# A recommender tower: five table fields picked by one-hot matmul and 21 gathered, in place of six and 20

## The chip, the cores and the metric

The kernel runs on one core of one Trainium2 chip. The metric is the device time of one execution in microseconds (us); lower is better. The engines are PE (TensorE, matmul), DVE (VectorE), ACT (ScalarE), POOL (GpSimd) and SP (SyncE, which issues DMAs here). Each runs its own list of instructions in order and waits on semaphores that the others raise.

## The reference

26 embedding tables of 1,000 to 125,000 rows of 32 floats are looked up for 2,048 samples; two layers of products between fields follow, their sums over the 32 places, and a small tower of three dense layers.

```python
def _cin_layer(x_prev, x0, W, b):
    return jnp.einsum('bik,bjk,hij->bhk', x_prev, x0, W) + b[None, :, None]
e = jnp.stack([tbl_0[ids[:, 0]], ..., tbl_25[ids[:, 25]]], axis=1)
x1 = _cin_layer(e, e, W1, b1)
x2 = _cin_layer(x1, e, W2, b2)
z = jnp.sum(jnp.concatenate([x1, x2], axis=1), axis=-1)
h = jnp.concatenate([z, dense_ctx], axis=1)
h = jnp.maximum(h @ W_top1 + b_top1, 0.0)
h = jnp.maximum(h @ W_top2 + b_top2, 0.0)
y = h @ W_top3
```

Fields 20, 23, 24 and 25 have tables of 1,250 rows, fields 2 and 10 of 1,000.

## The kernel before

The samples are cut into 16 tiles of 128. The fields are reordered (`ORDER`, L15): first 20 "cold" fields, then six "hot" ones (`HOT`, L14). The order is the same for tables, ids and weights, so it changes no sum.

**Cold fields.** POOL issues one indirect DMA per cold field and tile (L368 to L372). Each fetches one row of 32 floats for 128 samples into `gathered`, a ring of five tiles; a tile's slot is free once the transpositions of the tile five before are done (L367). The first 13 fields of a tile count on one semaphore, the other 7 on a second.

**Hot fields.** In the prologue the six small tables are loaded (`hot_n`, 125 partitions, L303) and cut by DVE into three bf16 parts in `hot_table` (L420 to L426: three casts and two subtractions). The ids are cast to f16, stored to memory (L335) and spread from there to 125 partitions per tile (`ids_b`, `spread_ids`, L309). Per tile, DVE writes `one_hot` with ten compares (`one_hots`, L494), PE multiplies it with `hot_table` into `ps_s` (`pick_rows`, L822), one matmul per field and chunk of 125 table rows, in two rounds (`ROUNDS`, L20), and DVE adds the three parts and places the rows behind the gathered ones (`place_rows`, L505).

```python
for c in range(HOT_CHUNKS):                       # one_hots
    last = nc.vector.tensor_scalar(one_hot[0:HOT_P, c, :, :], ids_b[t % 2][:, :, 0:P],
                                   row_no[:, c:c + 1], None, ALU.is_equal)
for jj, j in enumerate(ROUNDS[i]):                # pick_rows
    chunks = HOT_CHUNKS_OF[j]
    for c in range(chunks):
        last = nc.tensor.matmul(ps_s[:, jj * PARTS * DIM:(jj + 1) * PARTS * DIM],
                                one_hot[0:HOT_P, c, j, :], ...)
```

A row of `ids_b` is 130 long of which 128 are read; `one_hot` is dense.

**What follows per tile.** DVE transposes each half of 13 fields (`transposed`, L514; the second half waits for both placed rounds and all gathers of the tile), and multiplies the fields of each half among themselves into `prod` (`products`, L531). ACT copies the transposed tile into a block layout `bd` (`diagonal`, L654, four copies per tile). PE multiplies `prod` with `bd` (`triples`, L807, eight groups of 16 matmuls per tile), ACT evicts each group into `tt` (`triples_out`, L666), SP rearranges 14 pieces of it by DMA (`move_gx`, L316), and PE sums the terms (`z2_part`, L835; `z1_part`, L846) and runs the dense tower (`top1` to `top3`).

**The order** is written out by hand. Before the loop: weights are folded on PE, ACT and DVE (L794 to L805, L440 to L492), tiles 0 and 1 run with single waits. PE's loop (L924 to L946) interleaves, in step s, the triples of tile s, the picks of tile s+1 (first round behind the first group, second round behind the third), the sums of tile s-1 and the tower of tile s-2. DVE's loop (L600 to L613) does in step s the second half of tile s's products, then places and transposes tile s+1, writes the one-hots of tile s+2, and then the first half of the products of tile s+1. PE starts the picks of tile 0 only after all base evictions by ACT (L805).

Of the kernel before, what the change touches and what calls it, by code (L numbers as in the profile page):

```python
# [10 lines left out]
M1, M2 = HID1 // P, HID2 // P  # L11


HOT = [20, 23, 24, 25, 2, 10]  # L14
ORDER = [f for f in range(FIELDS) if f not in HOT] + HOT  # L15
HOTS = len(HOT)
COLD = FIELDS - HOTS
HOT_P, HOT_CHUNKS = 125, 10
HOT_CHUNKS_OF = [10, 10, 10, 10, 8, 8]
ROUNDS = [range(0, 3), range(3, 6)]  # L20
PARTS = 3
FIRST_HOT = 0

# [91 lines left out]
def wait(engine, sem, count):  # L115
    if count > 0:
        engine.wait_ge(sem, count)


def build(nc, ap, tables, out):  # L120
# [3 lines left out]
    with ctx:  # L124
# [158 lines left out]
        def hot_count(t):  # L283
            return t - FIRST_HOT + 1
# [90 lines left out]
        def _(dve):  # L375
# [129 lines left out]
            def place_rows(t, i):  # L505
                dve.wait_ge(rows_picked[i], hot_count(t))
                fields = ROUNDS[i]
                nf = len(fields)
# [276 lines left out]
        def _(pe):  # L785
# [36 lines left out]
            def pick_rows(t, i):  # L822
                pe.wait_ge(one_hot_ready, hot_count(t))

                wait(pe, rows_placed[1 - i], hot_count(t) - (1 - i))
                for jj, j in enumerate(ROUNDS[i]):
                    chunks = HOT_CHUNKS_OF[j]
                    for c in range(chunks):
# [216 lines left out]
def laid_out(inputs):  # L1045
# [10 lines left out]
    def second(codes):  # L1056
# [5 lines left out]
        "idx": ids[:, :, order].transpose(1, 0, 2),  # L1062
        "hot_ids": ids[:, :, HOT].transpose(0, 2, 1).reshape(TILES, HOTS * P),
        "dense": inputs["dense_ctx"].reshape(TILES, P, DENSE).transpose(1, 0, 2),
# [6 lines left out]
    hot = np.zeros((HOT_P, HOTS, HOT_CHUNKS, DIM), np.float32)  # L1071
    for j, f in enumerate(HOT):
        chunks = HOT_CHUNKS_OF[j]
        hot[:, j, 0:chunks] = inputs[f"tbl_{f}"].reshape(chunks, HOT_P, DIM).transpose(1, 0, 2)
# [26 lines left out]
```

## Time and profile before

| | us |
|---|---|
| median of 3 runs (lowest, highest) | 509.66 (507.93, 509.76) |
| the profiled execution | 510.5 |
| its span, first to last instruction | 508.7 |
| PE busy in the span | 462.6 |
| ACT, DVE, POOL busy | 361.0, 322.7, 319.9 |

The page gives each engine's busy time, the span in 40 slices, the chain of work that ended last and the costliest groups of instructions; the trace behind it answers by stretch of time, by line and by wait. Starts are counted from the first instruction. Bound to a stage, not to the whole span, the shares say which engine sets the pace: before about 118 us the kernel is in its prologue and its first two tiles, from there to about 488 us in the loop.

### The profile page before, as it was taken

How to read it: one execution, taken by the hardware profiler on the slowest of the kernel's cores; microseconds unless marked ns; L12 is line 12 of the kernel's file. 1: busy time of each engine (PE TensorE's matmuls, PEld its weight loads, DVE VectorE, ACT ScalarE, POOL GpSimd, SP SyncE). 2: the span in 40 equal slices, each digit the busy share in tenths (PEclk: the TensorE clock that was granted, in tenths of full speed). 3: DMA queues.
4: the chain of work that ended last, by engine and by line, in shares of the span. 5: the costliest groups of instructions: out<-in, count | busy, mean ns of one | idle time of the engine just before them, and what ended most of it. 6: DMA issues, size and time to landing. Idle time of an engine off the chain costs nothing.

```text
span 508.7 us, 12722 instructions
## 1 busy us (share of the span) xinstructions
PE 462.6 (91%) x4705; PEld 444.8 (87%) x4705; DVE 322.7 (63%) x1451; ACT 361.0 (71%) x889; POOL 319.9 (63%) x327
## 2 busy tenths in 40 slices
PE   2862856887999999999999999999999999999998
PEld 2532756787999999999999999999999999999997
DVE  5289979378776757575757575758585858564000
ACT  5573675754786869696969696877777887879643
POOL 5787887777777777777777777777777770000000
PEclk9796796897999999999999999999999999999999
DMA  8621000332111121212121111111111110000000
GB/s 282 152 50 31 11 11 13 77 72 35 15 18 32 20 34 17 35 17 34 17 35 15 34 17 30 23 23 28 22 31 20 31 19 6 8 3 6 4 6 3
DMA packets 29728, 17.03 MB, mean 33 GB/s; under 512 B 20277, under 2 KB 28645, under 8 KB 29666
## 3 DMA queue, kind: packets, MB, share of 16 engines
q0 software_dynamic: 10240, 5.26, 8.3%
q1 hardware_dynamic: 18994, 9.77, 7.4%
q10 hardware_dynamic: 432, 1.18, 0.8%
q8 instruction: 37, 0.61, 0.5%
q14 instruction: 25, 0.20, 0.1%
HBM read 14.77 MB, written 0.03 MB: 29 GB/s over the span
## 4 chain that ended last, share of the span: by engine, by line
PE 81%; ACT 3%; issue 1%; DVE 0%
PE ps_t L816 36%; PE ps_z L843 20%; PE ps_s L829 7%; PE ps L878 5%; PE ps L868 3%; PE ps L869 3%; PE ps L885 2%; ACT bd L620 1%; PE ps_z L853 1%; ACT tt L620 1%; PE ps L866 1%; PE ps_z L851 1%; PE ps_z L910 1%; PE ps L910 0%; PE ps_t L962 0%
## 5 line engine op out<-in xcount | busy, mean ns | idle before, releaser
L369 POOL DMA_INDIRECT gathered<-in_tbl,idx_all x320 | 319.1, 997 | 100.0 <-issue 97.2
L620 ACT ACTIVATE tt<-ps_t 32x96 f32<-32x96 f32 (+4 forms) x588 | 231.4, 393 | 93.6 <-PE ps_t L816 85.1
L816 PE MATMUL ps_t<-bd,prod 128*109 128x108 f32 (+1 forms) x2048 | 219.3, 264 | 23.2 <-issue 13.5
L816 PEld LDWEIGHTS ps_t<-bd,prod 128*109 128x109 f32 (+1 forms) x2048 | 208.7, 174 | 27.3 <-issue 26.7
L843 PE MATMUL ps_z<-tt,cw 128*128 128x128 f32 x928 | 118.1, 277 | 0.7 <-ACT late L693 0.7
L843 PEld LDWEIGHTS ps_z<-tt,cw 128*128 128x128 f32 x928 | 109.7, 192 | 1.1 <-issue 1.1
L551 DVE TENSOR_TENSOR prod<-et,ps_e 128x16 f32<-128x16 f32 (+3 forms) x832 | 94.3, 189 | 0.0
L557 DVE TENSOR_TENSOR prod<-et,ps_e 128x256 f32<-128x256 f32 (+2 forms) x192 | 81.7, 480 | 1.1
L620 ACT ACTIVATE bd<-et 32x864 f32<-32x864 f32 x64 | 60.1, 940 | 11.3 <-DVE et L522 9.9
L510 DVE TENSOR_REDUCE gathered<-ps_s 128x96 f32<-128x288 f32 x32 | 14.4, 451 | 84.2 <-PE ps_s L829 76.5
L501 DVE TENSOR_SCALAR one_hot<-ids_b,row_no 125x768 bf16<-125x768 f16 x160 | 53.7, 408 | 0.0
L829 PE MATMUL ps_s<-hot_table,one_hot 125*128 125x96 bf16 x896 | 45.5, 211 | 3.1 <-DVE one_hot L501 2.4
L829 PEld LDWEIGHTS ps_s<-hot_table,one_hot 125*128 125x128 bf16 x896 | 43.5, 101 | 3.8 <-issue 3.8
L545 DVE COPY prod<-et 128x208 f32<-128x208 f32 x32 | 9.6, 299 | 40.4 <-PE ps_t L816 40.4
L522 DVE STREAM_TRANSPOSE et<-gathered 128x416 f32<-128x416 f32 x32 | 31.7, 992 | 2.9 <-DVE gathered L510 2.4
L878 PE MATMUL ps<-late 128*128 128x128 f32 x240 | 29.5, 276 | 0.0
L878 PEld LDWEIGHTS ps<-late 128*128 128x128 f32 x240 | 28.0, 192 | 0.0
L868 PE MATMUL ps<-late 128*128 128x128 f32 x120 | 26.3, 301 | 0.0
L701 ACT ACTIVATE late<-ps,small 128x128 f32<-128x128 f32 x60 | 17.1, 368 | 12.3 <-PE ps L869 12.3
L541 DVE COPY ps_e<-et 128x208 f32<-128x208 f32 x64 | 23.6, 369 | 0.1
L869 PE MATMUL ps<-late 128*128 128x128 f32 x120 | 23.2, 275 | 0.0
L868 PEld LDWEIGHTS ps<-late 128*128 128x128 f32 x120 | 18.2, 192 | 0.5
(122 smaller groups left out, 238.7 us busy)
## 6 DMA issues: line engine op xcount, KB each, us to landing
gathered<-in_tbl,idx_all POOLq DMA_INDIRECT x320
ids_b<-hot_ids SPq DMA_DIRECT2D x16, 187.5 KB
late<-tt SPq DMA_DIRECT2D x144, 6.5 KB
bd<-in_w2t SPq DMA_DIRECT2D x2, 832.0 KB, 18.1
late<-in_wt ACTq DMA_DIRECT2D x2, 512.0 KB
tt<-in_hot SPq DMA_DIRECT2D x1, 937.5 KB
gathered<-in_wa SPq DMA_DIRECT2D x1, 840.0 KB, 6.4
tt<-in_wb SPq DMA_DIRECT2D x1, 840.0 KB, 9.2
```

The source lines that it names most:

```text
L369: pool.indirect_dma_start(out=gathered[:, b, f * DIM:(f + 1) * DIM], out_offset=None, in_=tables[f], in_offset=bass.IndirectOffsetOnAxis(a ...
L501: last = nc.vector.tensor_scalar(one_hot[0:HOT_P, c, :, :], ids_b[t % 2][:, :, 0:P], row_no[:, c:c + 1], None, ALU.is_equal)
L522: nc.vector.transpose(et[p][:, :, AT_HALF[n]:AT_HALF[n] + HALF].rearrange("p r f -> p f r"), gathered[:, b, n * HALF * DIM:(n + 1) * HALF ...
L551: return nc.vector.tensor_tensor(prod[h][:, :, at:at + count], e[:, :, f0 + p0:f0 + q + 1], e_ps[:, :, f0 + q:f0 + q + 1].broadcast_to([P, ...
L557: nc.vector.tensor_tensor(prod[h][:, :, at:at + ny * nx].rearrange("p r (y x) -> p r y x", x=nx), e[:, :, f0 + p0:f0 + p1].unsqueeze(2).br ...
L620: return nc.scalar.activation(dst, src, ACT.Copy)
L816: last = nc.tensor.matmul(ps_t[n][0:ROWS[n], j * RW:j * RW + QUADS * COLS], prod[h][:, r - h * HR, BASE[n]:BASE[n] + ROWS[n]], bd[p][:, r, ...
L829: last = nc.tensor.matmul(ps_s[:, jj * PARTS * DIM:(jj + 1) * PARTS * DIM], one_hot[0:HOT_P, c, j, :], hot_table[:, j, c, :, :].rearrange( ...
L843: nc.tensor.matmul(z2_ps, cw[:, i, :], tt[p][:, pieces[i][1], :], start=(i == 0), stop=(i == N_PIECES - 1))
L868: nc.tensor.matmul(ps_1[:, cols], wt1[:, 0, cols], z[:, 0, :], start=False, stop=False)
L869: last = nc.tensor.matmul(ps_1[:, cols], wt1[:, 1, cols], z[:, 1, :], start=False, stop=True)
L878: last = nc.tensor.matmul(ps_2[:, m * P:(m + 1) * P], wt2[:, c, m * P:(m + 1) * P], h1[:, c, :], start=(c == 0), stop=(c == M1 - 1))
```

## The change

Field 25 leaves the hot fields and becomes the last of the cold ones. Hot are five fields (three with ten chunks, two with eight), the second pick round has two fields, and 21 fields are gathered per tile. All shapes with `HOTS` shrink from six to five; the second half of a tile holds 8 gathered and 5 placed fields. Nothing else changes.

```diff
-HOT = [20, 23, 24, 25, 2, 10]
+HOT = [20, 23, 24, 2, 10]
 ORDER = [f for f in range(FIELDS) if f not in HOT] + HOT
 HOTS = len(HOT)
 COLD = FIELDS - HOTS
 HOT_P, HOT_CHUNKS = 125, 10
-HOT_CHUNKS_OF = [10, 10, 10, 10, 8, 8]
-ROUNDS = [range(0, 3), range(3, 6)]
+HOT_CHUNKS_OF = [10, 10, 10, 8, 8]
+ROUNDS = [range(0, 3), range(3, 5)]
```

## Rows read from the trace of the kernel before

**Rows 1.** The page, part 1 and 2: busy time of PE; granted clock in 40 slices.

```profile
PE 462.6 (91%) x4705; PEld 444.8 (87%) x4705; DVE 322.7 (63%) x1451; ACT 361.0 (71%) x889; POOL 319.9 (63%) x327
PEclk9796796897999999999999999999999999999999
```

**Rows 2.** Stretches of the loop: length; busy PE, PEld, DVE, ACT, POOL; clock, DMA share, GB/s.

```profile
164.48:190.95 26.48, 26.48 (x291) 26.04 (x290) 17.92 (x82) 20.67 (x50) 20.08 (x22) 1.00 0.16 26
426.48:452.95 26.48, 26.48 (x291) 26.04 (x289) 17.01 (x84) 20.66 (x50) 0.00 (x0) 1.00 0.02 5
```

**Rows 3.** The chain that ended last, in the loop: start, us, what.

```profile
127.88 1.53 PE ps_t L816 x16
129.41 1.11 PE ps_s L829 x26
148.43 1.28 PE ps_s L829 x30
```

**Rows 4.** Waits of DVE by releaser: us in total, times, longest.

```profile
DVE gathered L510 <- PE ps_s L829: 76.5, 16, 5.8
DVE prod L545 <- PE ps_t L816: 40.4, 14, 5.1
```

**Rows 5.** Timeline of DVE, prologue: start, us, line, operation, idle before.

```profile
26.82 1.16 DVE L422 CAST hot_table<-tt 125x1920 bf16<-125x1920 f32 x1 [7.48 <-DMA tt<-in_hot]
28.01 2.16 DVE L425 TENSOR_TENSOR tt<-tt,hot_table 125x1920 f32<-125x1920 f32 x1
35.97 3.07 DVE L501 TENSOR_SCALAR one_hot<-ids_b,row_no 125x768 bf16<-125x768 f16 x9
```

**Rows 6.** One stretch of the prologue, columns as in rows 2.

```profile
24.00:27.00 3.00, 1.89 (x7) 0.88 (x5) 0.18 (x1) 2.58 (x19) 2.09 (x4) 1.00 0.31 83
```

**Rows 7.** Timeline of PE, prologue.

```profile
28.72 2.06 PE L803 MATMUL ps_t<-gathered,bd 128*128 128x356 f32 x6 [2.84 <-DMA bd<-in_w2t]
39.18 1.44 PE L829 MATMUL ps_s<-hot_table,one_hot 125*128 125x96 bf16 x30 [2.40 <-DVE one_hot L501]
```

**Rows 8.** Timeline of ACT, prologue: the last base eviction.

```profile
37.25 0.22 ACT L620 ACTIVATE uv_mem<-ps 128x36 f32<-128x36 f32 x1
```

**Rows 9.** Timeline of SP's queue, prologue: the first spread of the ids.

```profile
30.88 66.65 SPq L312 DMA_DIRECT2D ids_b<-hot_ids  x4
```

**Rows 10.** Groups by form: columns as in the page's part 5, DVE.

```profile
L501 DVE TENSOR_SCALAR one_hot<-ids_b,row_no 125x768 bf16<-125x768 f16 x160 | 53.7, 408 | 0.0
L422 DVE CAST hot_table<-tt 125x1920 bf16<-125x1920 f32 x3 | 3.5, 1160 | 7.5 <-DMA tt<-in_hot 7.5
L414 DVE CAST wt1d<-prod 48x512 bf16<-48x512 f32 x2 | 0.9, 428 | 0.0
```

**Rows 11.** Timeline of DVE ahead of the loop.

```profile
106.56 0.46 DVE L510 TENSOR_REDUCE gathered<-ps_s 128x96 f32<-128x288 f32 x1 [3.56 <-PE ps_s L829]
108.05 3.32 DVE L501 TENSOR_SCALAR one_hot<-ids_b,row_no 125x768 bf16<-125x768 f16 x10
115.93 1.47 DVE L551 TENSOR_TENSOR prod<-et,ps_e 128x16 f32<-128x16 f32 x13
```

**Rows 12.** The chain that ended last, where the loop begins.

```profile
117.50 3.24 PE ps_t L816 x16
```

**Rows 13.** Timeline of POOL: first and last gather.

```profile
4.31 1.19 POOL L369 DMA_INDIRECT gathered<-in_tbl,idx_all  x1 [2.75 <-DMA idx_all<-in_idx]
419.65 0.94 POOL L369 DMA_INDIRECT gathered<-in_tbl,idx_all  x1 [0.30 <-issue]
```

**Rows 14.** Timeline of DVE: the last tile's second transposition.

```profile
448.93 1.00 DVE L522 STREAM_TRANSPOSE et<-gathered 128x416 f32<-128x416 f32 x1 [0.20 <-DVE gathered L510]
```

**Rows 15.** Timeline of ACT: first and last block copy of the last tile.

```profile
452.74 0.93 ACT L620 ACTIVATE bd<-et 32x864 f32<-32x864 f32 x1
463.03 0.92 ACT L620 ACTIVATE bd<-et 32x864 f32<-32x864 f32 x1
```

**Rows 16.** Timeline of PE: the last tile's first triples.

```profile
464.46 3.17 PE L816 MATMUL ps_t<-bd,prod 128*109 128x108 f32 x32
```

## The prediction

> **What bounds the kernel now.** I read the page's busy times first: PE leads with 462.6 of 508.7 us, and its clock is granted in full from about 127 us on [rows 1]. An average over stages proves nothing, so the stretches of the loop come next: one period is 26.48 us, and PE is busy for all 26.48 of it, early and late in the loop, while ACT has 20.7, DVE 17 to 18 and POOL 20.1 us of work in the same time [rows 2]. The chain of waits says the same: in the loop it runs along PE alone, and the picks stand in it as links, 30 matmuls in 1.28 us and 26 in 1.11 us [rows 3]. DVE waits for PE and not the other way: 16 times, 76.5 us in all, for a finished pick, and 14 times, 40.4 us, for triples [rows 4]. So in the loop a matmul that goes is worth its time on PE. Ahead of the loop it is different. DVE stands idle 7.48 us until the hot tables have landed, then builds the three parts, then the compares of tile 0 [rows 5], and PE's first pick waits 2.40 us for the last of those compares [rows 7]. There the chain is DMA, DVE, PE.
>
> **The change part by part.**
>
> *Picks on PE.* The second round falls from 26 to 16 matmuls per tile. Between the rounds of 30 and 26 lie four matmuls and 0.17 us [rows 3], 0.043 us each; ten are 0.43 us. The 13 picks made in the loop (tiles 3 to 15) are on the chain: 13 x 0.43 = 5.6 us. What PE does next needs evictions that ACT has made well before, since ACT has 5.8 us to spare in a period [rows 2], so no wait takes the place of these. The second pick of tile 2 is also in the way: DVE waits 3.56 us for it just before the loop [rows 11], so 0.43 us more. Those of tiles 0 and 1 lie beside longer work of DVE: nothing.
>
> *Hot tables.* 125 x 1920 floats are 960,000 bytes, after the change 800,000. While DVE waits for them the DMA engines are busy 0.31 of the time, five engines of sixteen, at 83 GB/s together [rows 6]. The 160,000 bytes are 1.9 us at that rate; if all sixteen engines carried them at the same rate each, 0.6 us. I take 1.5, nearer the upper end, because five is what the row shows. The second half of the folded weights stands behind the hot tables on SP's queue, and PE waits for it at 28.72 us [rows 7], so the base matmuls and ACT's evictions, which end at 37.47 us [rows 8], move forward with it; so do the ids.
>
> *The three parts.* Casts of 512 and 1920 columns take 428 and 1160 ns [rows 10]: 0.52 ns per column and 0.16 us fixed. A subtraction takes 2.16 us for 1920 [rows 5], 1.04 ns per column at that fixed part. With 320 columns fewer: 3 x 0.17 + 2 x 0.33 = 1.2 us, all on the chain.
>
> *The compares* are the uncertain part. Ten of 768 columns take 3.32 us [rows 11], 0.33 us from one to the next. At the casts' 0.52 ns per column 768 columns alone would take 0.40, so the compare is quicker per column than the casts. If its slope is half of theirs, 0.26, it has 0.13 us fixed. With 640 columns at that slope a compare takes 0.30 us, ten are 0.4 us shorter. With 640 at the casts' slope it takes 0.46, ten are 1.3 us longer. No row shows five runs of 128. Six runs fall into two equal halves and five don't, and a rate that no other row of DVE reaches is what I expect to be lost with that; I take +1.3 and keep -0.4 for the range. In the loop it is hidden either way: DVE stands 3 to 5.8 us at a time for PE [rows 4]. It counts where DVE is on the chain, twice: the compares of tile 0 ahead of the first pick [rows 5, 7], and those of tile 3, which stand between the transposition of tile 2 and the products (last at 115.93 to 117.40) for which PE begins the loop at 117.50 [rows 11, 12].
>
> The compare's rows show 768 columns in 0.33 us, 0.43 ns each with the fixed part in it, quicker than the casts [rows 10, 11]. The Trainium skill (VectorE: DVE Perf Modes, What auto-detection actually checks) says that one source and a destination use both ports only if their outermost counts are both even or equal, and take four 16-bit elements per cycle only then. By it the change goes from 6 runs against one run of 768 to 5 against one of 640, odd and not equal, and falls to two per cycle, which speaks against the change; the rows of before fit its first half, and none shows the second. By the rule the compares cost some 1.3 us more where they are exposed, without it nothing.
>
> *Reductions* in `place_rows`, second round: 288 columns become 192, at most 0.15 us of 0.46 [rows 11]; taken at nothing.
>
> *The spread of the ids* has five rows instead of six. It is issued at 30.88 us [rows 9], behind the same DMAs as the hot tables, and the compares followed from 35.6 without a wait [rows 5], so it needs at most 4.7 us. Moved forward by 1.5 it lands by 34.1 at the latest; DVE would be there at 33.0: 0 to 1.1 us of wait, taken at nothing since it is shorter.
>
> *One gather more per tile.* POOL's 320 gathers run from 4.31 to 420.6 us, 1.302 us apart on average and 1.24 at the end (0.94 and 0.30 before it) [rows 13]. It waits for nothing else. 16 more are 19.8 to 20.8 us: the last ends at 440.4 to 441.4. Its landing isn't shown; the nearest row, POOL's own wait for a DMA, is 2.75 us [rows 13], so 440.4 to 444.2. The transposition that needs it is at 448.93 [rows 14], and in my forecast at 442.9. It may thus wait up to 1.3 us. Behind it queue the products of the last tile on DVE, and ACT's four block copies wait for it. They have cover: ACT begins them at 452.74, 2.8 us after the transposition, and ends them at 463.95, 0.5 us ahead of PE's triples [rows 15, 16]. I take the gather at nothing, with 3.3 us of cover left of which it uses 1.3. In earlier tiles the margin is larger, since POOL needs about 26.1 us for 21 gathers at 1.24 and PE's new period is 26.05.
>
> *Sum.* Start: -1.5 (landing) -1.2 (parts) +1.3 (compares) = -1.4. The evictions by ACT would end at 36.0 and don't bind at 37.8. Ahead of the loop: -0.43 (pick) +1.3 (compares of tile 3) = +0.9. Loop: -5.6. Together -6.1 us. The span goes from 508.7 to 502.6, the profiled execution from 510.5 (1.8 around the span) to 504.4. The median of the runs is 0.84 below the profiled one, so from 509.66 to 503.6.
>
> **The rivals.**
>
> *The compares keep their rate.* For it: the same two-byte types and the same dense destination. Then they cost between -0.4 and 0 at each place: start -2.7 to -3.1 (no further, as ACT's evictions end at 36.0), ahead of the loop -0.4 to -0.8, loop -5.6: -8.7 to -9.5, the median at 500.2 to 501.0. Take 500.6.
>
> *The start gives little.* The landing moves by only 0.6, or the ids come late by 1.1: 504.5 to 505.6. Against it stands the row with five busy engines. The granted clock can do the same: the first triples of the loop run at half of full speed, 3.24 us for 16 matmuls, where later ones take 1.53 [rows 3, 12]; a rise that comes a little earlier or later is worth up to 1.7 us either way.
>
> *POOL becomes the pace.* PE's new period is 26.05, and 21 gathers at the average of 1.302 take 27.3. What saves the forecast is the head start. With landing at its upper bound, the cover of 3.3 us is used up when the last gather lands after 446.2, a mean of 1.310 us; each 0.01 us beyond costs 3.4 us, and PE, which then stands still, may be granted the lower clock on top. At a mean of 1.34 the last gather ends at 454.2 and lands by 457, so PE's last triples come 1.4 to 4.1 us later than before: 511 to 514, slower than before. It decides from 1.31 and turns the sign at about 1.33. Against it: 0.94 and 0.30 in the late row; the slow ones lie in the prologue and don't multiply with 21.
>
> *PE's saving is taken up by another wait.* ACT would have to fill 26 us with 20.7 of work; nothing in the rows speaks for it, and then 509 would stand.
>
> **How the numbers follow.** Forecast (compares slower): 0.45. Compares keep their rate: 0.28. Little from the start, or POOL a little late: 0.18, 504.5 to 506.5. POOL as pace beyond that, or saving taken up: 0.09, of which 0.04 end above 512. The range goes from 500.2, the better end of the first rival, to 506.2. About 0.5% (2.5 us) is what a measurement of this kernel can tell from no change: faster is below 507.1. Faster 0.88, same 0.08, slower 0.04.
>
> **What would show it.** Picks in the loop of 30 and 16 matmuls and a period of 26.05, PE busy throughout: the main term. The group of compares at 125x640: ten in 4.6 us (forecast) or at most 3.3 (rival). The landing of the hot tables near 25.3 and the first pick near 37.8. POOL's last gather near 441 and DVE's last second transposition waiting for it by no more than 1 to 2 us. I am wrong if PE shows idle time in the loop ahead of triples, which would mean that gathers or DVE set the pace, or if the first pick doesn't move.

## The result and the profile after

| | kernel before | changed kernel | difference |
|---|---|---|---|
| chip A, median (lowest to highest) | 509.7 (507.9 to 509.8) | 501.3 (500.8 to 502.0) | -8.4 |
| chip C | 506.7 (504.2 to 510.7) | 500.3 (499.4 to 502.1) | -6.5 |
| chip D | 507.1 (504.3 to 511.4) | 503.3 (500.2 to 505.0) | -3.9 |

On chip A, that of the result, the ratio is 0.9845, with an interval of 0.9820 to 0.9869: faster. The forecast was 503.6 us with 500.2 to 506.2, a difference of 6.1; the time fell by 8.4, 2.3 more. The runs fell on four chips, called A to D here; B comes below, without a run of the unaltered changed kernel. The lines of C and D were measured later, with the changed kernel run again as it is (ratios 0.9867, 0.9827 to 0.9907, and 0.992, 0.9889 to 0.995). The mean of the three differences is 6.3, but the intervals of A and D don't meet. What differs between them is therefore the main question here.

The profiled execution of the changed kernel on chip A took 501.99 us with a span of 500.2, 8.5 below the span of before. Its page, busy time of the engines and granted clock in 40 slices (before: [rows 1]):

```profile
PE 453.5 (91%) x4545; PEld 436.4 (87%) x4545; DVE 339.2 (68%) x1451; ACT 361.7 (72%) x889; POOL 330.8 (66%) x343
PEclk9895887897999999999999999999999999999999
```

PE lost 160 matmuls and 9.1 us. DVE has as many instructions as before and 16.5 us more work. Two periods of the loop (length; busy PE, PEld, DVE, ACT, POOL; clock, DMA share, GB/s), which answer to [rows 2]:

```profile
169.39:195.44 26.05, 26.05 (x280) 25.62 (x279) 19.14 (x86) 20.71 (x50) 19.65 (x22) 1.00 0.13 25
412.00:438.05 26.05, 26.05 (x281) 25.62 (x280) 19.12 (x84) 20.71 (x49) 18.35 (x20) 1.00 0.10 18
```

The period is 26.05 us and PE is busy for all of it; before it was 26.48. The chain that ended last (start, us, what), at the begin of the loop and in it, which answers to [rows 12] and [rows 3]:

```profile
111.02 0.93 ACT bd L620
111.95 2.93 issue
114.88 3.24 PE ps_t L816 x16
...
126.44 0.68 PE ps_s L829 x16
...
145.04 1.28 PE ps_s L829 x30
```

The second pick of a tile is 16 matmuls in 0.68 us where it was 26 in 1.11. The loop starts at 114.88 instead of 117.50. Ahead of it stand 2.93 us in which PE waits for nothing that the profile names; before, that piece was 1.78 us.

The prologue, DVE and PE (start, us, line, operation, idle before), which answer to [rows 5] and [rows 7], and the compares as a group, which answer to [rows 10]:

```profile
23.52 1.20 DVE L422 CAST hot_table<-tt 125x1600 bf16<-125x1600 f32 x1 [4.37 <-DMA tt<-in_hot]
24.76 1.83 DVE L425 TENSOR_TENSOR tt<-tt,hot_table 125x1600 f32<-125x1600 f32 x1
31.84 4.17 DVE L501 TENSOR_SCALAR one_hot<-ids_b,row_no 125x640 bf16<-125x640 f16 x9
```

```profile
36.16 1.44 PE L829 MATMUL ps_s<-hot_table,one_hot 125*128 125x96 bf16 x30 [2.64 <-DVE one_hot L501]
```

```profile
L501 DVE TENSOR_SCALAR one_hot<-ids_b,row_no 125x640 bf16<-125x640 f16 x160 | 73.2, 534 | 0.0
```

The hot tables landed 3.3 us earlier than in the profile of before. A compare became longer with fewer columns: 534 ns for 640, where 768 took 408. The first pick starts 3.0 us earlier.

POOL's last gather and DVE's last second transposition, which answer to [rows 13] and [rows 14]:

```profile
435.19 0.95 POOL L369 DMA_INDIRECT gathered<-in_tbl,idx_all  x1 [0.30 <-issue]
```

```profile
440.32 1.01 DVE L522 STREAM_TRANSPOSE et<-gathered 128x416 f32<-128x416 f32 x1 [0.20 <-DVE gathered L510]
```

The gathers end 4.2 us ahead of the transposition, which doesn't wait for them.

So the 8.5 us of the two spans fall into three: 3.0 are gained up to the first pick, 0.4 are given back from there to the begin of the loop (which comes 2.6 earlier), and 5.9 are gained from the begin of the loop to the end (391.2 us before, 385.3 after).

### The profile page after: what moved, and what is told of

It is laid out like the page before. It is cut to its first block, busy times and chain, and to the rows that moved or that the text cites. A ratio compares the mean times of both kernels' runs of the same rounds, so it can differ in the third digit from the quotient of the medians.

```text
span 500.2 us, 12418 instructions
## 1 busy us (share of the span) xinstructions
PE 453.5 (91%) x4545; PEld 436.4 (87%) x4545; DVE 339.2 (68%) x1451; ACT 361.7 (72%) x889; POOL 330.8 (66%) x343
## 4 chain that ended last, share of the span: by engine, by line
PE 80%; ACT 3%; issue 2%; DVE 1%
PE ps_t L816 37%; PE ps_z L843 20%; PE ps_s L829 6%; PE ps L878 5%; PE ps L868 3%; PE ps L869 3%; ACT tt L620 2%; PE ps L885 2%; PE ps_z L853 1%; ACT bd L620 1%; PE ps L866 1%; PE ps_z L851 1%; DVE prod L551 1%; PE ps_z L910 1%; DVE prod L557 0%
## 5 line engine op out<-in xcount | busy, mean ns | idle before, releaser
L369 POOL DMA_INDIRECT gathered<-in_tbl,idx_all x336 | 330.0, 982 | 104.6 <-issue 101.2
L501 DVE TENSOR_SCALAR one_hot<-ids_b,row_no 125x640 bf16<-125x640 f16 x160 | 73.2, 534 | 0.0
L510 DVE TENSOR_REDUCE gathered<-ps_s 128x96 f32<-128x288 f32 (+1 forms) x32 | 12.9, 403 | 74.8 <-PE ps_s L829 65.2
L829 PE MATMUL ps_s<-hot_table,one_hot 125*128 125x96 bf16 x736 | 38.1, 210 | 3.4 <-DVE one_hot L501 2.6
L829 PEld LDWEIGHTS ps_s<-hot_table,one_hot 125*128 125x128 bf16 x736 | 36.2, 100 | 4.1 <-issue 4.0
```

The lines of the kernel that those rows point to most:

```text
L369: pool.indirect_dma_start(out=gathered[:, b, f * DIM:(f + 1) * DIM], out_offset=None, in_=tables[f], in_offset=bass.IndirectOffsetOnAxis(a ...
```

## The experiments

The theory is the prediction's, with one correction from the result: the loop gives 5.6 us by the matmuls that are gone, the compares give some of the start back, POOL has cover, and the landing of the hot tables gave more than forecast. The rivals are that the saving of the loop comes from elsewhere, that the slower compares cost nothing, and that the start's gain is not the change's at all but the scatter of the landing.

### nine_out: the matmuls alone

The kernel before, with nine of the ten matmuls of field 25 left out. Gathers, loads and compares are as before.

```diff
-                    chunks = HOT_CHUNKS_OF[j]
+                    chunks = 1 if j == 3 else HOT_CHUNKS_OF[j]
```

> The kernel before, with nine of the ten matmuls of field 25 left out of the second pick round, so field 25's rows are picked from the first 125 table rows only; loads, compares and gathers as before. Theory (in the loop PE alone sets the pace): 9 x 0.043 = 0.38 us per tile, 13 tiles in the loop and one ahead of it, 5.4 us: 504.3, with a period of 26.09 in the loop. Rival (another engine's wait takes the place of the matmuls): 509.7 and idle PE in the loop.

This run, rows5, load6 and gather22 shared a chip (B) and its runs of the kernel before. Measured: 502.94 us against 508.15, 5.2 less (ratio 0.9907, 0.9879 to 0.9936). Its chain shows the shorter second pick:

```profile
125.91 0.72 PE ps_s L829 x17
144.55 1.28 PE ps_s L829 x30
```

Nine matmuls per tile are 117 in the loop, 5.0 us at 0.043 each, and PE has no idle time ahead of triples there. From the begin of its loop to the end the profiled execution took 386.3 us against 391.2 before, 4.9 less, with nearly the same granted clock in the first 7 us of the loop (0.58 and 0.59). The main term is shown: no wait takes the place of the matmuls. This run held a second result that mattered only later: it loads six tables, as before, and yet its first cast began at 23.71 us, where the profile of before had 26.82.

### rows5: the compares at their old rate

The changed kernel, with the rows of `one_hot` padded to 130 as those of the ids are, so that a compare reads five rows and writes five rows.

```diff
-        one_hot = sb("one_hot", [P, HOT_CHUNKS, HOTS, P], bf16)
+        one_hot = sb("one_hot", [P, HOT_CHUNKS, HOTS, P + 2], bf16)
...
-                    last = nc.vector.tensor_scalar(one_hot[0:HOT_P, c, :, :], ids_b[t % 2][:, :, 0:P],
+                    last = nc.vector.tensor_scalar(one_hot[0:HOT_P, c, :, 0:P], ids_b[t % 2][:, :, 0:P],
```

> The kernel after with one_hot padded to rows of 130, so that a compare reads five rows of 128 and writes five rows of 128. Theory (the compare lost its quick rate because five runs against one run of 640 don't split alike): ten compares fall from 4.56 to about 3.3 us, as long as six runs took, since the larger half has three runs either way. They lie twice on the chain, so the time falls by about 2.6 us, to 498.7. Rival (the rate hangs on the odd count of runs itself, or the compare's time has another cause): 4.5 us as now and 501.3.

Measured: 498.9 us against 508.15 (ratio 0.9825, 0.9801 to 0.985). The changed kernel itself was not run on this chip, so what the padding is worth is read from the trace and not from the times. The compares as a group, those of tile 0, and the chain at the begin of the loop:

```profile
L501 DVE TENSOR_SCALAR one_hot<-ids_b,row_no 125x640 bf16<-125x640 f16 x160 | 53.0, 404 | 0.0
```

```profile
32.34 2.97 DVE L501 TENSOR_SCALAR one_hot<-ids_b,row_no 125x640 bf16<-125x640 f16 x9
```

```profile
111.81 1.79 issue
113.60 3.12 PE ps_t L816 x16
```

The types, the columns and the tables are those of the changed kernel; only the destination's rows differ, and a compare falls from 534 to 404 ns. So the loss is one of the two shapes against each other, not of the smaller size. It is exposed at both places that the prediction named. From the landing to the first pick it is 11.1 us here (24.35 to 35.45) where the changed kernel takes 12.6 (23.52 to 36.16). Ahead of the loop the unnamed piece falls from 2.93 to 1.79, its length in the kernel before. The 1.5 and 1.1 us of the two places are close to the 2.6 of the theory. The Trainium skill (VectorE: DVE Perf Modes, What auto-detection actually checks) gives the faster rate to one source and a destination only if their outermost counts are both even or equal; five rows against one run of 640 are neither, five against five are equal. The trace agrees, 534 against 404 ns.

### load6: the bytes of the load

The changed kernel, with a sixth table's bytes loaded and not used.

```diff
-            sp.dma_start(hot_n, ap["hot"]).then_inc(s_hot, 16)
+            sp.dma_start(hot_all, ap["hot"]).then_inc(s_hot, 16)
```

> The kernel after, with the hot tables loaded at the size of six fields (the sixth is zeros that nothing reads): only the load is undone. Theory (the bytes on the few engines that carry the hot tables set the start): the tables land 1.9 to 3.3 us later than in the kernel after, near 25.4 to 26.8, the first pick moves by as much, and the time rises to 503.2 to 504.6. Rival (the landing differs from execution to execution, and the bytes matter little, 0.6 us): 501.3 to 501.9.

Measured: 502.8 us against 508.15 (ratio 0.9903, 0.9875 to 0.9932).

```profile
24.57 0.99 DVE L424 CAST hot_table<-tt 125x1600 bf16<-125x1600 f32 x1 [5.92 <-DMA tt<-in_hot]
```

Taken alone this says that the sixth table's bytes cost 1.05 us (24.57 against 23.52) and not 3.3. But nine_out, of the same size and on the same chip, landed at 23.71 and rows5, of the small size, at 24.35: the order of the sizes is not that of the landings. One execution of each kernel can't tell the bytes from the scatter, and the experiment is inconclusive on the size of this term. It is taken up again in the table below.

### gather22: one gather more

The changed kernel, with a second copy of one gather per tile into a place that nothing reads.

```diff
+                    if f == 0:
+                        pool.indirect_dma_start(
+                            out=spare[:, t, :], out_offset=None, in_=tables[0],
+                            in_offset=bass.IndirectOffsetOnAxis(ap=idx_all[:, t, 0:1], axis=0),
+                        ).then_inc(s_spare, 16)
```

> The kernel after with one gather more per tile, into a spare buffer that nothing reads. Theory (POOL has cover for 21 gathers but not for 22): at 1.25 us the last gather ends near 456 instead of 436.1 us; the last tile's second transposition waits for it, and beyond the cover of about 3.9 us PE waits too: 13 to 15 us more, 514 to 516, and more than that if PE is granted the lower clock in its waits. Rival (POOL is far from the pace): 501.3.

Measured: 515.94 us against 508.15, slower than the kernel before (ratio 1.0158, 1.0134 to 1.0182). The second transpositions of the last tiles, and POOL's last gather:

```profile
430.25 1.00 DVE L530 STREAM_TRANSPOSE et<-gathered 128x416 f32<-128x416 f32 x1 [5.30 <-DMA gathered<-in_tbl,idx_all]
457.73 0.99 DVE L530 STREAM_TRANSPOSE et<-gathered 128x416 f32<-128x416 f32 x1 [5.48 <-DMA gathered<-in_tbl,idx_all]
```

```profile
455.36 0.94 POOL L372 DMA_INDIRECT gathered<-in_tbl,idx_all  x1 [0.31 <-issue]
```

Here POOL is the pace: the two transpositions lie 27.48 us apart, 22 gathers at 1.25, and the chain runs through gathers and issues along POOL. So the rival's mechanism exists, as the prediction described it, and it decides between 21 and 22 gathers per tile. With 21 the gathers of one tile take 26.25 us against a period of 26.05, and the head start carries that to the end. With 22 each tile takes 1.4 us more than PE's period, and some 14 us are gone (515.94 here, 501.3 for the changed kernel on chip A). The granted clock stayed at 1.00 in those tiles, so the fear that PE would be slowed as well was not met.

### before_again and after_again: the same kernels on chip C

> The kernel before, profiled once more. The kernel with nine matmuls left out loads the hot tables as before and yet had them at 23.71 us, where the profile of before showed 26.82. Theory (the landing differs from execution to execution by some 3 us, and the late one of before was chance): the tables land anywhere between 23.5 and 27, and the first pick between 36 and 39.2 follows it. Rival (the late landing belongs to the six-field load): again 26.5 to 27, and a first pick near 39.

> The kernel after, on the chip of this call, beside the kernel before. Theory (picks 6.0, parts 1.2, less the longer compares 2.5, less bytes to land): 5 to 8.4 us faster than before, a ratio of 0.984 to 0.990. With the load's share at its full 3.3 us: 0.984; with none of it: 0.990.

Measured: before_again 507.2 us in one execution; after_again 500.28 (499.44 to 502.06) against 506.74. The first casts:

```profile
25.24 1.16 DVE L422 CAST hot_table<-tt 125x1920 bf16<-125x1920 f32 x1 [5.54 <-DMA tt<-in_hot]
```

```profile
21.35 0.99 DVE L422 CAST hot_table<-tt 125x1600 bf16<-125x1600 f32 x1 [2.29 <-DMA tt<-in_hot]
69.54 0.98 DVE L522 STREAM_TRANSPOSE et<-gathered 128x416 f32<-128x416 f32 x1 [2.69 <-DMA gathered<-in_tbl,idx_all]
```

The same kernels landed their tables 1.6 and 2.2 us earlier than on chip A. In after_again this early start met a wait that, of the earlier traces, only gather22's had: the second transposition of tile 1 stood 2.69 us for its gathers. So part of the early landing was lost: tile 1 came 0.15 us earlier than on chip A (69.54 against 69.69), where the first pick had come 2.4 earlier.

### load128: the landing far earlier

The changed kernel, with its hot tables loaded over 128 partitions instead of 125 (three of no use).

```diff
-            sp.dma_start(hot_n, ap["hot"]).then_inc(s_hot, 16)
+            sp.dma_start(hot_all, ap["hot"]).then_inc(s_hot, 16)
...
-    hot = np.zeros((HOT_P, HOTS, HOT_CHUNKS, DIM), np.float32)
+    hot = np.zeros((P, HOTS, HOT_CHUNKS, DIM), np.float32)
```

> The kernel after with the hot tables laid out over 128 partitions (three of them zeros that nothing reads), so that the load needn't stay on five engines. Theory (few engines carry the load and hold up what stands behind it): the tables land near 20 instead of 23.5 us, the folded weights behind them land earlier too, the first pick moves from 36.2 to about 33, and the kernel is some 3 us faster than after. Rival (the landing is set by something else, or ACT's evictions hold the pick): first pick at 34.4 or later and less than 2 us.

Measured: 501.21 us against 506.74, and 500.28 for after_again on that chip: no gain. DVE in the prologue, and the DMA share while the tables land (columns as in the windows above):

```profile
17.85 1.05 DVE L423 CAST hot_table<-tt 125x1600 bf16<-125x1600 f32 x1
...
69.22 0.98 DVE L523 STREAM_TRANSPOSE et<-gathered 128x416 f32<-128x416 f32 x1 [3.85 <-DMA gathered<-in_tbl,idx_all]
```

```profile
12.00:15.00 3.00, 1.43 (x3) 0.94 (x4) 1.52 (x3) 0.00 (x0) 2.63 (x2) 0.75 1.01 397
```

The first cast no longer waits for a DMA at all, and the first pick, at 31.81, waits 0.75 us for ACT's last base eviction instead. From 12 to 15 us the DMA engines are all busy in after_again as well (1.01), but they move 225 GB/s there and 397 here. With 125 partitions a stretch ahead of the landing follows in which 0.31 of them are busy, at 83 GB/s [rows 6]. The Trainium skill (DMA: Bandwidth & Descriptors, Why a DMA increments its semaphore by 16 and not by 1) says that a transfer is dealt to the largest number of engines up to 16 that divides the slowest count of both its sides, so five for 125 and sixteen for 128. The 0.31, five of sixteen, agrees; for 128 the row above can't tell the number, as other loads run beside it, but the higher rate and the earlier landing fit. And yet nothing came of it: tile 1's second transposition waits 3.85 us for its gathers and begins at 69.22, where the changed kernel on chip A began it at 69.69. The theory was right on the first pick, and the rival on the time, by a wait that neither named. An earlier landing is worth something only until tile 1's 42 gathers have landed.

When they land hangs on the early start too. In every profile two gathers between 50 and 75 us take 3.15 to 4.3 us each, and each of the two stands beside one block of six additions by which DVE folds weights. First the second such pair in the changed kernel on chip A (DVE, POOL), then POOL here, whose DVE block begins at 61.11:

```profile
65.32 3.25 DVE L459 TENSOR_TENSOR late<-late,tt 128x208 f32<-128x208 f32 x6
65.28 4.12 POOL L369 DMA_INDIRECT gathered<-in_tbl,idx_all  x1 [0.30 <-issue]
```

```profile
60.87 4.29 POOL L370 DMA_INDIRECT gathered<-in_tbl,idx_all  x1 [0.30 <-issue]
```

On chip A this slow gather is the 44th, and POOL is done with the 42nd at 63.72. Here, and in after_again, DVE is earlier, so that this gather falls among tile 1's 42, and POOL is done with them at 67.67 and 67.89. No run was made on the cause of the slow gathers; that they move with DVE's blocks is what the traces show.

### best: an early landing and the fast compare

The changed kernel, with the load over 128 partitions and the ids' rows without their gap, so that a compare reads one run of 640 and writes one run of 640.

```diff
-        ids_b = [sb(f"ids_b{p}", [HOT_P, HOTS, P + 2], f16) for p in range(2)]
+        ids_b = [sb(f"ids_b{p}", [HOT_P, HOTS, P], f16) for p in range(2)]
```

> The kernel after with the load over 128 partitions and with dense rows of ids (128, not 130), so that a compare reads one run of 640 and writes one of 640. Theory: ten compares in 2.8 to 3.0 us instead of 4.56, twice on the chain, 3.2 us, and 3 us from the load: 495 to 496 where after has 501.3; the last tile's second transposition then waits 4 to 6 us for its gathers, of which about 3.9 are covered, so up to 2 us may be lost again. Rival (the last gathers take all of it back): 498 to 499.

Measured: 498.92 us against 506.74 (ratio 0.9838, 0.98 to 0.9876), 2.3 below load128. The profiled execution took 496.80 us, the least of the six. A compare takes 388 ns. Tile 1 was again bound by its gathers (its second transposition at 68.06, after 2.53 us of wait), and the loop began at 110.58. Theory and rival had set out from 501.3 us, the changed kernel on chip A. The time is the rival's and its reason is not: the last tile's second transposition did wait 2.33 us for its gathers, but PE had no wait behind it ahead of triples, and from the begin of the loop to the end it took 1.0 us less than load128 (384.4 against 385.4). As far as the trace shows, what was lost was lost at tile 1.

### after_third and dense_ids: the compare alone, on chip D

The changed kernel as it is, and the same with the dense ids of the last diff alone.

> The changed kernel once more, as the base for the two others of this chip. Theory (loop 13 x 0.43 = 5.6 us, start and compares together 1 to 3 us by how the landing of the hot tables falls): 6.5 to 8.5 us below the kernel before on the same chip, 499 to 502 us if that is near 508. Rival (the 8.5 us between the two profiles were mostly the late landing of one profiled execution): no more than 5 us below.

> The changed kernel with the rows of the spread ids laid out without the gap of two elements, so that a compare reads one run of 640 and writes one run of 640. Theory (five runs against one run lose the compare's rate, and the loss is exposed twice, ahead of the first pick and ahead of the loop, about 1.3 us each): ten compares in 3.3 us or less, and 1.5 to 2.6 us below after_third. Rival (the compares are covered by the tile's gathers at the start, so that only those ahead of the loop count): the same rate, but 0.5 to 1.3 us below after_third.

Measured: after_third 503.26 us (500.20 to 505.02), dense_ids 499.30 (498.91 to 500.60), against 507.14 (ratios 0.992 and 0.985). For after_third the rival was right: 3.9 us below before. For dense_ids the gain over after_third is 4.0 us, more than either expected. The compares of dense_ids; the first cast of after_third; the chains at the begin of the loop, first after_third, then dense_ids; and one stretch ahead of it in the same order (columns as in the windows above):

```profile
L501 DVE TENSOR_SCALAR one_hot<-ids_b,row_no 125x640 bf16<-125x640 f16 x160 | 51.1, 391 | 0.0
```

```profile
25.34 0.99 DVE L422 CAST hot_table<-tt 125x1600 bf16<-125x1600 f32 x1 [5.72 <-DMA tt<-in_hot]
```

```profile
114.96 2.92 issue
117.89 3.23 PE ps_t L816 x16
```

```profile
110.85 1.69 issue
112.54 2.95 PE ps_t L816 x16
```

```profile
86.00:96.00 10.00, 7.59 (x54) 6.54 (x53) 8.80 (x40) 8.30 (x20) 7.56 (x9) 0.83 0.08 15
```

```profile
86.00:96.00 10.00, 7.25 (x70) 6.35 (x68) 4.75 (x24) 8.03 (x19) 7.56 (x9) 1.00 0.27 44
```

The profiled execution of after_third took 505.02 us and began its loop at 117.89, later than the profiled one of the kernel before (117.50). From there to its end it took 385.3 us, as on chip A. All that it lost, it lost at the start. The extra gain of dense_ids has parts that aren't the compare's. Ahead of the first pick the fast compare gained nothing here, since ACT's last base eviction released that pick and not the compares, which were done 1.8 us earlier:

```profile
36.85 1.45 PE L829 MATMUL ps_s<-hot_table,one_hot 125*128 125x96 bf16 x30 [0.75 <-ACT uv_mem L620]
```

Its first cast began 1.3 us earlier than in after_third, and its first pick ran 1.1 us shorter, at the full clock (shown under the landing, below). From tile 1 to the loop it took 42.6 us, where after_third took 45.3 and rows5, with nearly the same compare, 44.3. In the stretch from 86 to 96 us its granted clock is 1.00, all at 2.4 GHz, and in after_third and in rows5 it is 0.83, a part of it at 1.2. Of the kernels with five fields only dense_ids, best, after_again and gather22 have 1.00 there, and they are the four with the shortest way from tile 1 to the loop (42.6, 42.5, 43.8 and 43.7); the others have 0.83 and 44.3 to 45.3. That is worth about 1.5 us, and since after_again is the changed kernel itself, the compare doesn't decide it alone.

### before_load128: fewer gathers in front of the early landing

The kernel before with the load over 128 partitions, so that 40 gathers instead of 42 stand ahead of tile 1.

> The kernel before (six picked, 20 gathered) with its hot tables loaded over 128 partitions instead of 125, the last three of no use. With five fields this load landed at 16 us and gave nothing, because the second half of tile 1 then waited for its 42nd gather at about 69 us. Theory (tile 1's gathers are the floor of the start): with 40 gathers the floor lies two gathers, 2.5 us, earlier, at 66.5 to 67; the loop then starts 43 to 45 us behind it, at 109.5 to 112, against 115.3 to 117.5 in the kernel before, and the time falls by 3.5 to 6 us against it. Rival (another chain, the folding of the weights on PE, ACT and DVE, is the floor, the same in both): the second transposition of tile 1 doesn't wait for gathers, the loop starts at 113.5 to 115, and the time falls by 1 to 3 us.

Measured: 504.63 us against 507.14 (ratio 0.9945, 0.9914 to 0.9976). This is 2.5 us less, as the rival said. The rest stands between the two: tile 1's second transposition waits for gathers, but by 1.15 us only, and begins at 67.62, 1.6 earlier than in load128; the loop begins at 112.52. Without that wait DVE would have been there at 66.5. With the landing out of the way the first pick waits for ACT's last base eviction:

```profile
33.15 1.45 PE L830 MATMUL ps_s<-hot_table,one_hot 125*128 125x96 bf16 x30 [0.75 <-ACT uv_mem L621]
```

So both hold in part: the gathers of tile 1 are a floor that lies lower with 40 of them, if by 1.6 and not by 2.5 us, and the chain of weight folding that ends with this eviction bounds the first pick. In dense_ids, load128 and best it does so too.

## Why the prediction was right or wrong

One table shows the start. It has a line for each profiled execution (us from the first instruction; what stands between is the difference): the first cast, the first pick, the second transposition of tile 1 (with "gathers" where it waited for them), the begin of the loop, and from there to the end of the span.

| kernel | first cast | first pick | tile 1 | loop | rest |
|---|---|---|---|---|---|
| before | 26.82 | 39.18 | 73.02 | 117.50 | 391.2 |
| before_again | 25.24 | 37.61 | 71.07 | 115.28 | 390.1 |
| nine_out | 23.71 | 36.08 | 69.78 | 113.94 | 386.3 |
| after | 23.52 | 36.16 | 69.69 | 114.88 | 385.3 |
| after_again | 21.35 | 33.78 | 69.54 (gathers) | 113.34 | 385.3 |
| after_third | 25.34 | 37.77 | 72.60 | 117.89 | 385.3 |
| load6 | 24.57 | 37.00 | 70.38 | 115.45 | 385.3 |
| load128 | 17.85 | 31.81 | 69.22 (gathers) | 114.34 | 385.4 |
| rows5 | 24.35 | 35.45 | 69.33 | 113.60 | 384.3 |
| dense_ids | 24.01 | 36.85 | 69.97 | 112.54 | 384.6 |
| best | 17.93 | 32.37 | 68.06 (gathers) | 110.58 | 384.4 |
| before_load128 | 18.25 | 33.15 | 67.62 (gathers) | 112.52 | 391.2 |
| gather22 | 23.22 | 35.64 | 71.14 (gathers) | 114.87 | 398.9 |

*Picks on PE: right.* The last column is the same to 0.1 us in the five executions with the changed kernel's compares and 21 gathers, 385.3, against 391.2 and 390.1 for the kernel before. The forecast was 5.6; 5.9 came on chip A. The 390.1 of before_again go with a higher granted clock in the first 7 us of the loop (0.76, where the execution on chip A had 0.59); against dense_ids and rows5, which had 0.76 and 0.80 there, it is 5.5 and 5.8. And nine_out, which changes nothing else, gave 5.2 of time, and 4.9 in the last column for the nine matmuls.

*The parts and the compares: right.* From the first cast to the first pick, the kernel before takes 12.36 and 12.37 us, nine_out 12.37, the changed kernel 12.43, 12.43 and 12.64. The prediction set -1.2 against +1.3; +0.1 to +0.3 came. With the fast compare it is 11.10 (rows5). A subtraction fell from 2.16 to 1.83 and a cast from 1.16 to 0.99, as worked out. Ten compares take 4.56 us; the forecast was 4.6, and the rival that they keep their rate is refuted by the group's 534 ns.

*Ahead of the loop: right.* From tile 1 to the loop it is 45.2 and 45.3 us after, 44.5 and 44.2 before. The forecast was +0.9; +0.7 to +1.1 came. In after_again, with the higher clock in this stretch, it is 43.8, and the loss doesn't show. The unnamed piece of the chain shows the compares of tile 3 in it: 2.93 against 1.78, and 1.79 in rows5.

*The landing of the hot tables: mis-sized, and most of the excess of the two profiles.* The term was "-1.5 (landing)"; the two profiles of chip A show -3.3, and the first pick, forecast near 37.8, came at 36.16. Of the 2.4 us by which the spans differ more than forecast, 1.8 are this term; the steps from the first cast to the loop gave 0.3 less back than forecast, and the loop 0.3 more. The other steps hold in later executions, and this one doesn't repeat. Loads of the large size landed at 26.82, 25.24, 23.71 and 24.57, mean 25.1; loads of the small size at 23.52, 24.35, 23.22 (gather22), 21.35, 25.34 and 24.01, mean 23.6. The difference of the means is 1.5, as forecast, but a single landing lies up to 2.3 us from its mean, more than the whole term; with four and six landings the difference isn't clear of that scatter, so the term's size isn't shown, and that 1.5 came out may be luck. The profile of before on which the sum was built is the latest landing of all, and the one of after an ordinary one. The failed step is that the start of one profiled execution was taken for the kernel's start. The range should have held some 2 us for it by itself; it held 1.3 (1.9 less 0.6). In the three profiles of the changed kernel the rest of the program is 385.3 us each time, and only the begin of the loop moves: 114.88, 113.34, 117.89. So what differs between them is the start. That the start also makes the medians differ, 8.4, 6.5 and 3.9 us by chip, is argued and not shown: the executions without a profile have no start to read, and on chip A the medians differ by as much as the two profiles do.

Why a landing comes early or late, and whether that goes with the chip, isn't settled: each kernel has one profile per chip. Nor is it the only thing that scatters: the granted clock from 86 to 96 us was 1.00 in after_again and 0.83 in the two others, about 1.5 us. The prediction had named the clock, but for the first matmuls of the loop. Of the 3.0 us by which after_third's loop began later than that of after, 1.8 are the landing, and 1.3 arise between the first pick and tile 1 (34.83 against 33.53). Of these, 1.1 are the first pick itself, whose 30 matmuls took 2.56 us there at a granted clock of 0.50, that is 1.2 GHz, where they took 1.44 in after:

```profile
37.77 2.56 PE L829 MATMUL ps_s<-hot_table,one_hot 125*128 125x96 bf16 x30 [2.28 <-DVE one_hot L501]
```

In both PE had waited for DVE ahead of it, 2.28 and 2.64 us; why the clock differed isn't shown.

*The gather: nothing, as forecast, but sized too high.* The last gather was to end at 440.4 to 441.4 and ended at 436.1, 15.5 us later than before for 16 gathers and not 19.8 to 20.8. In the loop a gather takes 1.25 us with its pause, 20.0 for 16. But the kernel before had 30 gathers of more than 0.97 us in its loop, all of them beside its compares, and the changed kernel two; against the usual 0.945 us that is 2.3 us less. The gathers ahead of the loop were 2.2 us shorter in all as well. Together that is the 4.5 us. So the wait of up to 1.3 us never came. The mean pitch was 1.287, below the 1.31 from which the rival decides; gather22 shows that the rival was near.

*The other rivals.* "PE's saving is taken up" is refuted by a period of 26.05 with PE busy throughout. "The start gives little" forecast 504.5 to 505.6, a gain of 4.1 to 5.2 us. It was refuted on chip A; on chip D the gain of 3.9 us lies at its lower end. In the profile of that run the start lost to a late landing and to the clock, which the rival had named, though for the first matmuls of the loop; the ids weren't late, for the compares followed the parts without a wait.

*What was not forecast:* that tile 1's gathers bound the start. The prediction looked for POOL's extra gather at the end of the program, where its margin is smallest after a long run; but 42 gathers must also land before tile 1 can go on, at 68 to 69.5 us in the executions that waited for them. Its sentence that the margin is larger in earlier tiles is wrong for tile 1, where after_again had none. The change moved this floor up by two gathers, and an early start by a slow one. In chip A's execution it wasn't reached, so it cost nothing there.

*A better version.* The changed kernel with the fast compare is below the changed kernel in all pairs on one chip: dense_ids by 4.0 us, best by 1.4 against after_again and by 2.3 against load128. The 1.4 is about as large as the scatter of the two runs (496.8 to 499.7 and 499.4 to 502.1), and of the 4.0 the compare has only a part, as said above. dense_ids needs one line.

## What to carry to other kernels

A term on an engine that is busy without a gap can be counted instruction by instruction, and where the granted clock is alike it repeats to a tenth of a microsecond; a term that hangs on a DMA's landing in the prologue has to be read from several executions before a microsecond of it is worth forecasting. When a size changes, look at the shapes of source and destination together: a compare with a sixth less to do took 31% longer because its two sides were cut differently. An engine with spare time in the average has its own deadlines at both ends: moving work to it needs its margin looked up at the first tile as well as at the last.

## What the runs showed of the hardware

- A compare from f16 to bf16 over 125 partitions took 408 ns for 768 columns as six runs into one, 534 for 640 as five into one, 404 as five into five and 388 to 391 as one into one.
- With a load over 125 partitions the first operation on it began at 21.4 to 26.8 us, after a stretch with 0.31 of the DMA engines busy at 83 GB/s; over 128 partitions the engines moved 397 GB/s from 12 to 15 us (225 with 125 partitions, in after_again), and at 17.9 to 18.3 us DVE found it landed.
- 22 indirect gathers of 128 rows per tile cost 27.5 us, 1.25 each, and nothing that the other engines did in the loop changed that by more than 0.2 us a gather; in the prologue, seven or eight gathers took 17 to 21 us in all. Two of them, of 3.15 to 4.3 us, stood beside DVE's two blocks of six f32 additions of 128x208 (3.2 to 3.3 us each) in all 13 profiles, wherever these blocks lay.
- With the same instructions on PE, the granted clock from 86 to 96 us was 1.00 in one execution of the changed kernel and 0.83 in two others. In the first 7 us of the loop it was 0.76, 0.78 and 0.80 in dense_ids, best and rows5, where PE had been idle for 4.4 to 4.5 us, and 0.65 and 0.64 in the changed kernel after 5.6 to 5.7; those three then took 0.7 to 1.0 us less from the begin of the loop to the end. What decides it isn't shown: the kernel before had 0.76 in before_again and 0.59 in the execution of chip A, and 1.1 us less of rest in the first.
